# Cross-attention on one core: head sums in two PSUM banks, one norm per 128 queries, and a reordered pipeline

**Profiler page.** One profiled execution on the slowest core, in us unless ns is written; L12 is line 12 of the kernel. 1 busy time (PEld: TensorE's weight loads), 2 busy tenths in 40 slices (PEclk: granted clock), 3 DMA queues, 4 the chain that ended last, 5 costly groups with the idle time before them and its releaser, 6 DMA issues.

```text
span 1326.9 us, 33852 instructions
## 1 busy us (share of the span) xinstructions
PE 1198.2 (90%) x12350; PEld 1119.7 (84%) x12350; DVE 1095.0 (83%) x2438; ACT 833.3 (63%) x1795; POOL 823.9 (62%) x1004
## 2 busy tenths in 40 slices
PE   6999877689999999999999999999999999999986
PEld 5898877578888888888888888888888888888885
DVE  4688857488888888888888888888888888888883
ACT  3343435277667777777777777777777777777761
POOL 0111110067777777777777777777777777777783
PEclk9999989599999999999999999999999999999996
DMA  5388887645444544444444454444444444444431
GB/s 165 67 196 167 168 155 141 110 86 117 108 110 111 115 111 105 109 115 113 111 115 113 108 117 111 109 108 109 109 109 109 108 110 109 109 108 110 97 72 41
DMA packets 361460, 151.29 MB, mean 114 GB/s; under 512 B 298640, under 2 KB 350864, under 8 KB 360016
## 3 DMA queue, kind: packets, MB, share of 16 engines
q1 hardware_dynamic: 361296, 149.13, 50.6%
HBM read 88.17 MB, written 39.90 MB: 97 GB/s over the span
## 4 chain that ended last, share of the span: by engine, by line
PE 37%; DVE 37%; issue 8%; ACT 6%; SPq 4%; POOL 1%; DMA 1%; DVEq 0%; POOLq 0%; ACTq 0%
DVE stats L1205 8%; DVE q_hi_lo L1192 7%; PE ps_a L748 7%; PE ps_b L748 6%; DVE values L1249 5%; PE ps_o L822 5%; PE ps_m L767 4%; ACT q_hi_lo L967 3%; PE ps_s L791 3%; DVE y L1239 3%; DVE aT_lo L1226 3%; PE ps_s L797 3%; PE ps_a L840 2%; PE ps_k L189 2%; DVE aT L1228 2%
## 5 line engine op out<-in xcount | busy, mean ns | idle before, releaser
L1320 POOL TENSOR_TENSOR prob_lo<-prob,prob_hi 128x512 f16<-128x512 f32 (+1 forms) x448 | 488.6, 1096 | 186.3 <-ACT prob_hi L987 179.6
L986 ACT ACTIVATE prob<-ps_s 128x512 f32<-128x512 f32 (+1 forms) x448 | 255.0, 569 | 255.1 <-PE ps_s L797 254.9
L791 PE MATMUL ps_s<-q_hi_lo,keys 128*128 128x256 f32 x960 | 257.2, 304 | 4.9 <-DMA q_hi_extra<-q_hi_lo 4.9
L987 ACT ACTIVATE prob_hi<-ps_s 128x512 f16<-128x512 f32 (+1 forms) x448 | 252.3, 563 | 0.0
L797 PE MATMUL ps_s<-q_hi_extra,keys 128*128 128x256 f32 x960 | 235.1, 281 | 0.7 <-ACT q_hi_extra L976 0.7
L1205 DVE TENSOR_REDUCE stats<-ps_m 128x8 f32<-128x552 f32 x320 | 230.6, 721 | 0.0
L1329 POOL TENSOR_TENSOR attn<-heads 128x128 f32<-128x128 f32 (+1 forms) x256 | 157.8, 617 | 76.1 <-DVE heads L1219 76.0
L822 PE MATMUL ps_o<-values,prob_hi 128*128 128x68 f16 (+7 forms) x3328 | 197.3, 195 | 4.3 <-DVE heads L1219 2.6
L822 PEld LDWEIGHTS ps_o<-values,prob_hi 128*128 128x128 f16 x3328 | 168.7, 98 | 25.7 <-DVE heads L1219 2.2
L822 PE MATMUL ps_o<-values,prob_lo 128*128 128x68 f16 (+3 forms) x1664 | 188.1, 195 | 0.0
L791 PEld LDWEIGHTS ps_s<-q_hi_lo,keys 128*128 128x128 f32 x960 | 172.5, 190 | 5.6 <-DMA q_hi_extra<-q_hi_lo 4.3
(11 more groups left out here) (179 smaller groups left out, 3109.3 us busy)
## 6 DMA issues: line engine op xcount, KB each, us to landing
x_in<-in_x_dram SPq DMA_DIRECT2D x64, 320.0 KB, 3.0
q_hi_extra<-q_hi_lo SPq DMA_DIRECT2D x64, 320.0 KB, 3.4
x_keep<-in_x_dram SPq DMA_DIRECT2D x64, 320.0 KB, 3.9
out_dram<-y SPq DMA_DIRECT2D x128, 160.0 KB, 2.9
k_scratch<-k_stage SPq DMA_DIRECT2D x16, 770.0 KB, 5.8
keys<-k_scratch SPq DMA_DIRECT2D x256, 48.1 KB, 2.1
ctx_in<-in_ctx_dram SPq DMA_DIRECT2D x64, 128.0 KB, 2.8
keys<-k_scratch SPq DMA_DIRECT2D x256, 24.1 KB, 1.9
```

The lines of the kernel that those rows point to most:

```text
L791: mm(ps, keys[:, n, 0, quad, c:c + P], q_hl[n][:, quad, :], start=i == 0, stop=False)
L986: nc.scalar.activation(prob[:, s, 0:w], ps_s[RING[s]][:, 0:w], ACT.Exp)
L987: nc.scalar.activation(prob_hi[par(b)][:, s, 0:w], ps_s[RING[s]][:, 0:w], ACT.Exp).then_inc(s_hi, 1)
L1320: nc.gpsimd.tensor_tensor(prob_lo[par(b)][:, s, 0:w], prob[:, s, 0:w], prob_hi[par(b)][:, s, 0:w], ALU.subtract).then_inc(s_lo, 1)
```

**Timings so far.**

- time of the profiled execution: 1328.71 us
- its span: 1326.9 us
- TensorE busy over the span: 1198.2 us, 90%
- VectorE busy: 1095.0 us, 83%
- ScalarE, GpSimd busy: 833.3 us (63%), 823.9 us (62%)
- granted TensorE clock, mean: 0.972
- TensorE busy from 0 to 20 us: 8.25 us
- TensorE busy from 200 to 270 us: 49.51 us, granted clock 0.73
- TensorE busy from 1250 us to the end at 1327: 59.23 us

**Reference program.**

```python
B, S, D, C = 64, 256, 320, 512        # batches, queries, model width, context width
HEADS, DH = 20, 16                    # 77 context rows: 69 of text, 8 of image
q = split_heads(x @ w_q)
out_text = softmax(q @ k.T / 4) @ v                 # k, v = text @ w_k, text @ w_v
out_ip = softmax(q @ k_ip.T / 4 + mask_ip) @ v_ip   # from the last 8 rows; mask from four boxes
out = merge_heads(out_text + out_ip) @ w_out + b_out + x
```

**Change tried.** In the loop:
- the 40 slots are summed in two halves of 20, each in a bank of its own (ps_o has two banks, ps_s two where it had three); VectorE norms both halves at once, and GpSimd adds text and image heads of 128 queries in one go;
- the factor of the batch is no longer multiplied in the norm but in the two steps that split the transposed attention;
- the third q projection goes to ps_a, where the first has been read, and stats are transposed into ps_b, after that projection;
- the split products wait for the first lo half ahead of the first matmul, and for the second half ahead of the seventh; the second copy of the extra rows reads SBUF and not PSUM;
- order on TensorE, VectorE, ScalarE and GpSimd as in the diff.

In the setup: the text tails are loaded, transposed and projected ahead of the image tails, and the tail values of the second half of the batches are split in the loop's first steps.

```diff
+def bank_tiles(half):
+    out = []
+    for t, (g, s0, _) in enumerate(PARTS):
+        first = 2 * GHEAD[g] + s0
+        a, b = max(first, half * BANK_SLOTS), min(first + NSLOTS[t], (half + 1) * BANK_SLOTS)
+        if b > a:
+            out.append((t, a - first, b - a, a - half * BANK_SLOTS))
+    return out
...
-            ps_o = st.enter_context(nc.psum_tensor("ps_o", [P, 512], fp32))
-            ps_s += [st.enter_context(nc.psum_tensor(f"ps_s{n}", [P, 512], fp32)) for n in (1, 2)]
+            ps_o = st.enter_context(nc.psum_tensor("ps_o", [P, 2, 512], fp32))
+            ps_s += [st.enter_context(nc.psum_tensor("ps_s1", [P, 512], fp32))]
...
 # TensorE
                     def project(b, m):
-                        pe.wait_ge(s_xlo, at(b, 1, 1))
                         if m == 2:
-                            pe.wait_ge(s_qlo, at(b, QUADS, 4))
-                        ps = (ps_a, ps_b, ps_b)[m]
+                            pe.wait_ge(s_qlo, at(b, QUADS, 2))
+                        if m == 1:
+                            pe.wait_ge(s_xlo, at(b, 2, 2))
+                        ps = (ps_a, ps_b, ps_a)[m]
...
                         for n, (a, ww) in enumerate(terms):
+                            if n == 0:
+                                pe.wait_ge(made, count - 1)
+                            if n == 6:
+                                pe.wait_ge(made, count)
...
                     def scores(b, s):
-                        wait(pe, s_hi, b, PAIRS, [-3, 0, -1, 1, 2, 3, 5][s])
+                        wait(pe, s_hi, b, PAIRS, s - 1)
...
-                            ps = ps_s[RING[s]][:, o * S:(o + 1) * S]
+                            ps = ps_s[(b[1] + s) % 2][:, o * S:(o + 1) * S]
...
                     def sum_heads(b, u):
-                            pe.wait_ge(s_lo, at(b, PAIRS, (3, PAIRS)[u]))
-                        wait(pe, s_nm, b, UNITS, u)
+                            pe.wait_ge(s_lo, at(b, PAIRS, (4, PAIRS)[half]))
+                        if half == 0:
+                            wait(pe, s_nm, b, NT, t)
...
                     def attn_transpose(b, A, Bs):
                         if Bs:
-                            pe.wait_ge(s_ex, at(b, 2, 6))
+                            pe.wait_ge(s_ex, at(b, 2, 5))
...
                     def step(pe, b, n):
-                        if Bs:
-                            scores(b, 0)
                         if A:
                             max_scores(a, 0)
                         if Cs:
                             sum_heads(c, 0)
+                        if Bs:
+                            scores(b, 0)
...
+                        if E:
+                            project(e, 2)
                         if A:
                             stats_transpose(a, E, Ds)
-                        if E:
-                            project(e, 2)
...
 # VectorE
-                        def norm(u):
-                            ns = UNIT_SLOTS[u % 2]
-                            o = ps_o[:, 0:ns * 17].rearrange("p (n c) -> p n c", c=17)
-                            dve.wait_ge(s_pv, at(c, UNITS, u + 1))
-                            nc.vector.reciprocal(inv[:, 0:ns], o[:, :, 0]).then_inc(s_inv, 1)
-                            nc.vector.scalar_tensor_tensor(
-                                out=heads[u % 2][:, 0:ns, :], in0=o[:, :, 1:17], scalar=fac[:, c[1]:c[1] + 1],
+                        def norm(t):
+                            o = ps_o[:, :, 0:BANK_SLOTS * 17].rearrange("p h (n c) -> p h n c", c=17)
+                            dve.wait_ge(s_pv, at(c, UNITS, 2 * t + 2))
+                            nc.vector.reciprocal(inv[:].rearrange("p (h n) -> p h n", h=2), o[:, :, :, 0]).then_inc(s_inv, 1)
+                            nc.vector.tensor_tensor(
+                                heads[t][:].rearrange("p (h n) c -> p h n c", h=2), o[:, :, :, 1:17],
...
 # the order of VectorE's step after it
+    maxima(0); spread_values(0); spread_values(1); spread_values(2); a_lo(); maxima(1); norm(0)
+    finish(0); maxima(2); finish(1); maxima(3); x_lo(); maxima(4); image_maxima()
+    q_lo(0); q_lo(1); norm(1); q_lo(2)
 # and before it
-    maxima(0); norm(0); a_lo(); maxima(1); norm(1); spread_values(0); finish(0); maxima(2); finish(1)
-    spread_values(1); maxima(3); x_lo(); norm(2); maxima(4); q_lo(0); q_lo(1); norm(3)
-    spread_values(2); q_lo(2)
...
 # ScalarE
                         if Bs:
                             exps(6)
+                        if E:
+                            q_hi(2)
                         if A:
                             extra()
-                        if E:
-                            q_hi(2)
...
 # GpSimd
-                        if A:
-                            wait(pool, s_et, a, 1, 0)
...
-                            nc.gpsimd.tensor_copy(stats[:, :, R_MASK:R_MASK + NIP], ...)
                         if Bs:
                             rest(0)
+                            rest(1)
                         if Cs:
                             add_heads(0)
...
                             rest(5)
                             rest(6)
+                        if E:
+                            place_mask(off(b, 2))
                         if Cs:
-                            add_heads(3)
+                            add_heads(1)
```

More of the change, by code:

```diff
@@ L34 @@
 PAIRS = -(-TILES // 2)
-RING = [0, 1, 2, 0, 1, 2, 1]
-UNIT_GROUPS = [(0,), (1, 2)]
-UNIT_SLOTS = [2 * sum(GROUPS[g] for g in gs) for gs in UNIT_GROUPS]
 UNITS = NT * 2
+BANK_SLOTS = H
 SLOT = 34
@@ L232, in _, with load_tail, load_weight @@
                     def _(sp):
-                        sp.dma_start(ident[:], c_ident).then_inc(s_ident, 16)
-                        for n, g, count in TILES_IN:
+                        def load_tail(n, g, count):
                             for o in range(count):
                                 sp.dma_start(tail_in[n][g][o * NB:(o + 1) * NB, :], ctx[:, ROW0[n] + 2 * g + o, :]).then_inc(s_tin[n][g], 16)
[L237 to L242, removed]
+                        def load_weight(n):
+                            w = (w_k, w_v, w_k_ip, w_v_ip)[n]
+                            sp.dma_start(raw_w[n % 2][:], w.rearrange("(k p) n -> p k n", p=P)).then_inc(s_w[n], 16)
+                        sp.dma_start(ident[:], c_ident).then_inc(s_ident, 16)
+                        for u in range(TEXT_TILES):
+                            load_tail(*TILES_IN[u])
+                            if u == 1:
+                                load_weight(0)
+                        load_weight(1)
+                        for u in range(TEXT_TILES, len(TILES_IN)):
+                            load_tail(*TILES_IN[u])
+                        sp.wait_ge(s_split, 2)
+                        load_weight(2)
+                        for pair in range(2):
+                            load_pair(sp, pair)
+                        sp.wait_ge(s_split, 4)
+                        sp.wait_ge(s_most, 1)
+                        load_weight(3)
+                        for pair in range(2, 4):
                             load_pair(sp, pair)
@@ L247, in _, with transposes @@
                         pe.wait_ge(s_ident, 16)
-                        for u, (n, g, count) in enumerate(TILES_IN):
+                        def transposes(u):
+                            n, g, count = TILES_IN[u]
                             w = count * NB
@@ L256, in _, with project_keys, project_values @@
                             last.then_inc(s_t, 1)
-                        for m in range(3):
-                            cols = slice(m * P, m * P + KW[m])
[L259 to L268, removed]
+                        def project_keys(n, m):
+                            if m == 0:
+                                pe.wait_ge(s_tlo, (TEXT_TILES, len(TILES_IN))[n])
+                                pe.wait_ge(s_split, (2, 6)[n])
+                            if 3 * n + m >= 4:
+                                pe.wait_ge(s_klo, 3 * n + m - 3)
+                            cols = slice(m * P, m * P + KW[m])
+                            w = (wk, wki)[n]
+                            three(k_bank(n, m)[0:KW[m], 0:NB * WIDTH[n]], lambda a, k: w[a][:, k, cols],
+                                  lambda b, k: tailT[n][b][:, k, :]).then_inc(s_k, 1)
+                        def project_values(u):
+                            n, g, count = TILES_IN[u]
                             if g == 0:
-                                pe.wait_ge(s_split, 2 * n + 6)
+                                pe.wait_ge(s_split, (4, 8)[n])
                             if u >= 2:
@@ L276, in _, with tail_hi @@
                                   lambda b, k: w[b][:, k, :]).then_inc(s_v, 1)
+                        for u in range(TEXT_TILES):
+                            transposes(u)
+                        for m in range(3):
+                            project_keys(0, m)
+                        transposes(3)
+                        transposes(4)
```

(126 more changed lines are left out.)

168 lines of the change are left out of this document (52 added, 116 removed).

**After the run.** Change in run time: -2.2%.

The changed kernel takes 1301.26 us (median of 4 runs, 1299.6 to 1301.75) against 1330.28 us for the kernel before beside it: a ratio of 0.978, interval 0.9762 to 0.9797, so 29 us less.

A forecast was written before the change was run, and what follows sets the result against it. The prediction took TensorE to bound the kernel: 0.65 us idle gone less 0.2 us of matmuls, net 0.45 us over 64 batches (-29 us), plus 4 us in setup, gave 1329 - 33 = 1296 us, 8 in 10 between 1276 and 1322.

The forecast's parts named there:

- a gain has to come out of TensorE's idle time: Steady stretch: TensorE, busy 283 of 300 us, bounds the kernel, so gains must come from its 0.94 us idle a batch.
- the second should shrink: TensorE's wait before the first output projection for both halves of aT, 0.31 us a batch, was to get smaller.
- The first should go: TensorE's wait before the third q projection, until VectorE empties the second bank, 0.48 us a batch, was to vanish.
- I count 0.65 us of idle time gone: TensorE in the loop: total idle time removed per batch, from the two named waits and the small remaining ones.
- Six cost 0.2 us a batch: Head sums on TensorE: a value tile straddling the banks adds six matmuls a batch, costing 0.2 us.
- VectorE gets 1.1 us of slack: Norms on VectorE: merging takes them from 3.3 to about 2.2 us a batch, so small remaining waits shrink.
- Text first, and seven tail tiles moved, should give 4 us: Setup ahead of the loop: text first and seven tail tiles moved behind the loop's start, saving 4 us.
- The strongest way to slower: Two score banks and a late GpSimd mask: new waits of 0.55 us a batch, 1335 us; slower by over 0.2%: 0.11.

**Why the prediction was right in its sum and wrong in its terms.**

The time was forecast at 1296 us, between 1276 and 1322; it came at 1301, faster by 29 us for a forecast 33. The direction holds; that a gain has to come out of TensorE's idle time holds for half of it. The account of the causes does not, and that the sum came so close is luck: a gain sized far too small and a loss that the forecast did not have were nearly equal.

**The main cause is the finer waits.** The split products now wait for the two lo halves one after the other, and VectorE starts on each half when ScalarE's copy of that half is done. Put alone into the kernel before, this took it from 1328.51 to 1288.53 us, 40 us, more than the whole change brings. Of the 40 us, VectorE's early start brings 28 (1301.96 us beside 1329.68 with TensorE waiting once for both halves), and the attention's side (aT and the output projection) without the x side (xT and the q projections) brings 29 (1300.54 us beside 1329.68). In the changed kernel, too, the gain hangs on it: with TensorE's second wait taken out for the output projections alone, and VectorE's early start left in, it took 1330.11 us beside 1328.51 for the kernel before, no gain at all. The prediction held this for the smaller of two terms, "the second should shrink", priced within TensorE's wait of 0.31 us a batch, and gave VectorE's early start no term. What it missed is that the half-finished pair held up several engines one behind the other: before the change VectorE waited 0.25 us a batch for ScalarE's second copy of aT and 0.46 for that of xT (4.5 and 8.5 us of the stretch from 600 to 900 us, 18.3 batches). Those waits are nearly gone from the kernel with the finer waits alone, and its batch takes 15.74 us for 16.35.

**The rest of the change, taken together, gives back about 10 us** (a ratio of 0.978 for 0.970 with the finer waits alone), because what it could bring is lost at one place. The sum of heads was moved ahead of the first scores, and so the second norm, VectorE's division of the summed heads of 128 queries, came into the chain that closes each batch; TensorE waits 7.7 us of 300 for it, 0.41 us a batch. With only that place moved back the kernel took 1276.73 us, 24 us less than the changed one (ratios 0.9602 and 0.978). With that done, the whole change is about 13 us better than the finer waits alone (0.9602 and 0.9703): the other parts, taken together, were worth having.

**"The first should go"** names the other wait: the one of the third q projection for VectorE's reads of the second bank, 0.48 us a batch. It did go. In the changed kernel it was worth about a third of that. With the projection back in the second bank the changed kernel took 1311.85 us, about 11 us more, 0.16 us a batch: the wait on the norm, which stood behind it, is absent from that kernel's chain.

**"I count 0.65 us of idle time gone"** is the step that failed. TensorE's idle time fell from 0.94 us to 0.77 us a batch (14.4 us of the 300 us stage, 18.8 batches): the q wait was replaced by the wait on the norm, and the output projection still waits 0.38 us a batch. Idle time gives only 0.17 of the 0.36 us a batch. The other 0.18 is busy time, 15.40 to 15.22 us a batch, although the kernel has more matmuls. It belongs to the finer waits as well: alone in the kernel before they gave 289.37 busy us in 300, 15.18 a batch. Part of it shows at the first q projection, whose eight matmuls took 1.17 us in the chain before and 0.94 with the finer waits; with the x side left as before they took 1.09, and the mean of its products of hi with hi, one of which opens it, stayed at 334 ns, for 332 before and 280 with the finer waits on both sides. So a part of what a late half costs TensorE stands in its busy rows. How it gets there is not settled.

**"Six cost 0.2 us a batch"**, said of the matmuls that the second bank adds, was at least five times too much. The prediction priced the new matmuls at the mean of the old, but the extra ones only split the columns of a tile that was there: where nothing holds them up, two halves of 21 matmuls take 0.65 us each, 1.30, and the old units of 15 and 24 took 0.51 and 0.78, 1.29. So the cost is about 0.02 to 0.04 us a batch.

**"VectorE gets 1.1 us of slack"** from the merged norms was nearly so: norms took 4 x (551 + 277) ns = 3.31 us a batch and take 2 x (825 + 402) = 2.45, 0.86 us less; all of VectorE's work fell from 14.4 to 13.6 us a batch. Norming each bank by itself again cost 22 us, so this part counts, but not as slack: by its chain half of it because the second norm stood in there, half because the first delays the maxima that a later matmul waits for.

**"Text first, and seven tail tiles moved, should give 4 us"** ahead of the loop: they gave about one. TensorE's first projection starts 4.2 us sooner (14.01 for 18.22 us), but the setup's second block starts only 0.9 us sooner. The first exponential comes at 263.7 us for 262.8 in this pair, later and not sooner; over all traces it comes at 261.0 to 263.7 us in the six kernels with the new setup (median 262.2) and at 262.4 to 264.1 in the five with the old (263.6). The chain of waits from 240 us to there is, in both kernels, the sync engine issuing one transfer after another and then the copy of q, which the first scores wait for. The changed kernel, from 255.48 us (SPq is the sync engine's issue of a transfer):

```profile
255.48 0.48 SPq L679
...
256.42 0.44 SPq L679
...
257.86 4.49 DMA q_hi_extra<-q_hi_lo
262.39 0.58 PE ps_s L877
```

What the sum had not counted is the drain after the last exponential, 23.2 us for 28.3. The two banks of head sums are not the main reason: with the finer waits alone, and one bank, it takes 25.0 us already (one trace of each). The granted clock of TensorE over the drain was 0.60 before, 0.73 with the finer waits alone and 0.85 in the changed kernel, so part of the difference may be clock; no run separates it from the shorter waits and from the second bank.

**The strongest way to slower**, new waits on two score banks in place of three or on a mask that comes late, did not come: neither stands among TensorE's waits in the steady stretch. The new wait was another one, on the norm. The ring of two was not tested by itself.

The Trainium skill, page "Perfetto Trace Analysis", section "Optimizing Scalar/DVE Operations", says that where these engines aren't saturated but cause bubbles elsewhere, breaking up instructions may let work complete sooner, while grouping helps a saturated engine. This case agrees with the first in a nearby form: the instructions were two already and only their signals were split, and that brought 40 us. Grouping paid although VectorE wasn't saturated by its share (busy 254 of 300 us, 85%): splitting its norms in two cost 22 us, because they stood in the chain that closes a batch.

**What to carry to other kernels.**

When the trace shows an engine waiting for a pair of results of which it first needs one, signal them one by one along the whole line (the producer's producer too), and order the consumer's work so that the late one comes last: here that was a few lines, and the largest gain of the change. Before moving a piece forward in one engine's order, write down the closed chain of a steady batch (each piece releases the next, the last the first of the next batch) and ask what the moved piece waits for; if that is not yet in the chain, it may come in. And a removed wait is worth its own row only until the next wait behind it; here the row said 0.48 us a batch and the wait was worth 0.16, while the finer waits, sized by the row of 0.31 at TensorE, were worth 0.61 (rows of 0.25 and 0.46 at VectorE went with it).

**What the runs showed of the hardware.**

A reciprocal on VectorE over PSUM costs much more per element than a multiply: 274 ns for 20 columns (in the kernel that norms each bank by itself) and 402 ns for 40, so 6.4 ns a column, while the multiply by the inverse takes 491 ns for 320 and 825 for 640, 1.04 ns a column. Merging two reciprocals therefore saved only 146 ns of 548.

VectorE's spread of values (a multiplication of the loaded values by a mask) and GpSimd's addition of the bias both take longer where they overlap. In the kernel before, one spread of 800 columns runs beside the addition, and one of 800 and the short one of 480 don't:

```profile
602.23 0.40 DVE L1249 TENSOR_TENSOR values<-raw_v,own_rows 128x480 f16<-128x480 f16 x1
...
608.35 0.56 DVE L1249 TENSOR_TENSOR values<-raw_v,own_rows 128x800 f16<-128x800 f16 x1
...
610.47 0.90 DVE L1249 TENSOR_TENSOR values<-raw_v,own_rows 128x800 f16<-128x800 f16 x1
```

```profile
610.89 1.89 POOL L1357 TENSOR_TENSOR x_keep<-x_keep,bias 128x640 f32<-128x640 f32 x1
```

In the changed kernel the spreads have moved away from it: all three, back to back, take 1.37 us, where they took 0.40 + 0.56 + 0.90 = 1.86 apart, 0.34 of it the overlap with the addition (0.90 for 0.56). The addition takes 1.57 us:

```profile
613.07 1.37 DVE L1335 TENSOR_TENSOR values<-raw_v,own_rows 128x800 f16<-128x800 f16 x3
```

```profile
604.93 1.57 POOL L1426 TENSOR_TENSOR x_keep<-x_keep,bias 128x640 f32<-128x640 f32 x1
```

The Trainium skill, page "Perfetto Trace Analysis", section "Optimizing Scalar/DVE Operations", says that GpSimd and VectorE share an SBUF read port. The longer rows where the two overlap agree with that, but no run separated it from another cause.
